# Scan steps as one contiguous product, layer 1's keys and values in pieces between them, context loaded early

### Which function is being tuned?

```python
# layer 0, eight heads of 64
x = residual + mha(layernorm(x), layernorm(ctx), W_qkv, b_qkv, W_o, b_o)
U = (layernorm(x) @ W_in.T + b_in) @ Bmat                 # 64 numbers per token
def step(s, u_t):
    s = silu(s @ A.T) + u_t
    return (s, s)
_, states = scan(step, zeros((B, 64)), U.transpose(1, 0, 2))   # 2048 tokens, in order
x = x + einsum('tbs,sh->bth', states, Cmat) + (program_probs.mean(1) @ W_prog.T + b_prog)[:, None, :]
# layer 1, sixteen heads of 64, on the same context, some keys masked
q, k, v = x @ Wq + bq, ctx @ Wk + bk, ctx @ Wv + bv
x = layernorm(softmax(mask(q k' / 8)) v @ Wo + bo + x)
```

### What does the change do?

- Layer 0 takes its tokens in turns: a tile of 128 is token s of each of a batch's 128 chunks, so its rows in x lie 16 rows apart; x1 is kept in that order, and layer 1 stores to y with the same stride.
- `hu` has, for each batch and each of the 16 turns, 129 columns side by side. A scan step is one product of both batches (2 times 128 contiguous columns) and one activation.
- Context and key bias are loaded during layer 0; the context is transposed before the first step.
- After each step come two of a keys job's four products (16 steps), then one of a values job's four (16 steps); two values jobs are left behind the scan. The part of 64 rows is the first of each half of the values.
- Wq is loaded and split before Wo; only the pads of `kbd` and `v` are zeroed; the flag is set before the last values are kept.

```diff
+def in_turns(x):
+
+    x = x.rearrange("(b c s) d -> b s c d", b=BATCH, s=CHUNK)
+    return lambda tile: x[tile // CHUNK, tile % CHUNK]
+
+
+def in_tiles(x):
+
+    return lambda tile: x[tile * P:(tile + 1) * P, :]
+
...
-            hu=sb("hu", [P, BATCH, 1 + SEQ], F32),
+            hu=sb("hu", [P, BATCH, CHUNK, 1 + CHUNKS], F32),
...
+                    keep["cx"] = cr.enter_context(nc.sbuf_tensor("cx1", [P, 3, D], F32, side="right"))
+                    keep["bk"] = cr.enter_context(nc.sbuf_tensor("bk_col", [P, 2 * KC], F32, side="right"))
                     with ExitStack() as cw:
-                        run_layer(nc, cw, sem, 0, keep, l0, a["x"], scratch,
-                                  [a[w].rearrange("(k p) n -> p k n", p=P) for w in ("Wk", "Wv")])
+                        run_layer(nc, cw, sem, 0, keep, l0, in_turns(a["x"]), in_tiles(scratch),
+                                  [a[w].rearrange("(k p) n -> p k n", p=P) for w in ("Wk", "Wv")], early=a)
...
-                run_layer(nc, cw, sem, 1, keep, l1, scratch, y_dram, gain=(a["gamma"], a["beta"]))
+                run_layer(nc, cw, sem, 1, keep, l1, in_tiles(scratch), in_turns(y_dram), gain=(a["gamma"], a["beta"]))
...
-    jobs += [("values", (g, half)) for half in range(W // D) for g in range(3)]
+    jobs += [("values", (g, half)) for half in range(W // D) for g in (2, 0, 1)]
...
-    JOB_BANKS = 5
-    FIRST_JOB = 4
-
-    def jobs_after(step):
-
-        if step is None:
-            return range((SCAN_STEPS - FIRST_JOB + 1) // 2, len(jobs))
-        n, odd = divmod(step - FIRST_JOB, 2)
-        return [n] if n >= 0 and not odd and n < len(jobs) else []
-
-
-    before = hu[:, :, 0:SEQ].rearrange("p b (c s) -> p b c s", s=CHUNK)
-    state = hu[:, :, 1:1 + SEQ].rearrange("p b (c s) -> p b c s", s=CHUNK)
+    Z, GOODS, FIRST_BANK = 0, 1, 2
+    JOB_BANKS = 8 - FIRST_BANK
+    job_bank = lambda n: bank[FIRST_BANK + n % JOB_BANKS]
+    KEY_STEPS = 2 * U
+    settled_after = ("values", (0, 1))
+
+
+    def pieces_after(step):
+
+        if step < KEY_STEPS:
+            return [(3 + step // 2, k) for k in range(2 * (step % 2), 2 * (step % 2) + 2)]
+        n, k = divmod(step - KEY_STEPS, KC)
+        return [(FIRST_VALUES + n, k)]
+
+    left = [(n, k) for n in range(FIRST_VALUES + (SCAN_STEPS - KEY_STEPS) // KC, len(jobs)) for k in range(KC)]
+
+    state = lambda t: hu[0:STATE, :, t, 1:1 + CHUNKS]
...
-        nc.gpsimd.memset(cx[0:2 * GAP, 2, :], 0.0).then_inc(padded, 1)
+        zero = Chain(pool, zeroed)
+        for e in range(2):
+            off = l1["kbd"][HD * e:HD * e + HD, 0, :, :, KEYS * (1 - e):KEYS * (1 - e) + KEYS]
+            zero.then(nc.gpsimd.memset(off.bitcast(F32), 0.0))
         nc.gpsimd.memset(ones[:], 1.0).then_inc(consts, 1)
-        nc.gpsimd.memset(l1["kbd"][:].bitcast(F32), 0.0).then_inc(zeroed, 1)
-        nc.gpsimd.memset(l1["v"][:].bitcast(F32), 0.0).then_inc(zeroed, 1)
+        pool.wait_ge(consts, 1)
+        for first in (HD, V_LOW + HD):
+            zero.then(nc.gpsimd.memset(l1["v"][:, :, :, first:first + HD].bitcast(F32), 0.0))
+        zero.then(nc.gpsimd.memset(l1["v"][:, :, :, V_REST:VW].bitcast(F32), 0.0))
 
     @block.tensor
     def _(pe):
-        def scan_step(t, s):
-
-            for b in range(BATCH):
-                pe.wait_ge(h_ready, BATCH * s + b + 1)
-                nc.tensor.matmul(bank[b][0:STATE, 0:CHUNKS], aa[:], before[:, b, :, bass.ds(t, 1)],
-                                 start=True, stop=True).then_inc(z_ready, 1)
-
-        def run_job(n):
+        def scan_step(moving, s):
+
+            pe.wait_ge(h_ready, s + 1)
+            nc.tensor.matmul(bank[Z][0:STATE, 0:BATCH * CHUNKS].rearrange("p (b c) -> p b c", b=BATCH), aa[:], moving,
+                             start=True, stop=True).then_inc(z_ready, 1)
+
+        def before(t):
+
+            return hu[:, :, t - 1, 1:1 + CHUNKS] if t else hu[:, :, CHUNK - 1, 0:CHUNKS]
+
+        def piece(n, k):
             kind, i = jobs[n]
-            before = n - JOB_BANKS
-            if before < 3:
-                after(pe, drained, before + 1)
-            elif before < FIRST_VALUES:
-                pe.wait_ge(keys_kept, before - 3 + 1)
+            x = job_bank(n)
+            if k == 0:
+                last_user = n - JOB_BANKS
+                if last_user < 3:
+                    after(pe, drained, last_user + 1)
+                elif last_user < FIRST_VALUES:
+                    pe.wait_ge(keys_kept, last_user - 3 + 1)
+                else:
+                    pe.wait_ge(values_kept, last_user - FIRST_VALUES + 1)
+            if kind == "keys":
+                last = nc.tensor.matmul(x[:, 0:CW], stk[:, k, P * i:P * i + P], ct[:, k, :], start=(k == 0), stop=(k == KC - 1))
             else:
-                pe.wait_ge(values_kept, before - FIRST_VALUES + 1)
-            x = bank[3 + n % JOB_BANKS]
-            if kind == "ctxT":
-                pe.wait_ge(small_in, SMALL)
-                last = context_transposes(nc, x, cx, i, ident)
-            elif kind == "keys":
-                if i == 0:
-                    pe.wait_ge(keep["room_in"], 16 * 2)
-                    pe.wait_ge(drained, after_job["ctxT", 2])
-                for k in range(KC):
-                    last = nc.tensor.matmul(x[:, 0:CW], stk[:, k, P * i:P * i + P], ct[:, k, :],
-                                            start=(k == 0), stop=(k == KC - 1))
-            elif kind == "values":
                 group, part = i
-                for k in range(KC):
-                    tile = context_tile(ct, ct_rest, group, k)
-                    last = nc.tensor.matmul(x[0:tile.shape[1], :], tile, stv[:, k, D * part:D * part + D],
-                                            start=(k == 0), stop=(k == KC - 1))
-            last.then_inc(filled, 1)
-
-
+                tile = context_tile(ct, ct_rest, group, k)
+                last = nc.tensor.matmul(x[0:tile.shape[1], :], tile, stv[:, k, D * part:D * part + D],
+                                        start=(k == 0), stop=(k == KC - 1))
+            if k == KC - 1:
+                last.then_inc(filled, 1)
+
+        pe.wait_ge(keep["cx_in"], EARLY)
+        for n in range(3):
+            context_transposes(nc, job_bank(n), cx, n, ident).then_inc(filled, 1)
+        pe.wait_ge(keep["room_in"], 16 * 2)
         for step in range(SCAN_STEPS):
-            scan_step(step % CHUNK, step)
-            for n in jobs_after(step):
-                run_job(n)
-        for n in jobs_after(None):
-            run_job(n)
-        pe.wait_ge(consts, 1)
-        pe.wait_ge(goods_ready, 1)
-        nc.tensor.matmul(bank[2][0:1, 0:1], good[:], ones[0:STATE, 0:1], start=True, stop=True).then_inc(goods_summed, 1)
+            scan_step(before(step % CHUNK), step)
+            if step == 0:
+                pe.wait_ge(drained, after_job["ctxT", 2])
+            for n, k in pieces_after(step):
+                piece(n, k)
+        for n, k in left:
+            piece(n, k)
+            if jobs[n] == settled_after and k == KC - 1:
+                pe.wait_ge(consts, 1)
+                pe.wait_ge(goods_ready, 1)
+                nc.tensor.matmul(bank[GOODS][0:1, 0:1], good[:], ones[0:STATE, :], start=True, stop=True).then_inc(goods_summed, 1)
         pe.wait_ge(flag_ready, 1)
         unsettled = pe.value_load(flag[0:1, 0:1], min_val=0, max_val=1)
         with pe.If(unsettled > 0):
             with pe.Fori(0, CHUNKS - ROUNDS, 1) as r:
-                with pe.Fori(0, CHUNK, 1) as t:
-                    scan_step(t, r * CHUNK + t + SCAN_STEPS)
+                scan_step(before(0), r * CHUNK + SCAN_STEPS)
+                with pe.Fori(0, CHUNK - 1, 1) as t:
+                    scan_step(hu[:, :, bass.ds(t, 1), 1:1 + CHUNKS], r * CHUNK + t + SCAN_STEPS + 1)
...
     @block.scalar
     def _(act):
-        def scan_step(t, s):
-
-            for b in range(BATCH):
-                act.wait_ge(z_ready, BATCH * s + b + 1)
-                nc.scalar.activation(state[0:STATE, b, :, bass.ds(t, 1)], bank[b][0:STATE, 0:CHUNKS].unsqueeze(2),
-                                     ACT.Silu).then_inc(h_ready, 1)
-
-        act.sem_inc(h_ready, BATCH)
-        def empty_bank(n):
-            kind, i = jobs[n]
+        z = bank[Z][0:STATE, 0:BATCH * CHUNKS].rearrange("p (b c) -> p b c", b=BATCH)
+
+        def scan_step(out, z, s):
+
+            act.wait_ge(z_ready, s + 1)
+            nc.scalar.activation(out, z, ACT.Silu).then_inc(h_ready, 1)
...
         for step in range(SCAN_STEPS):
             if step == SCAN_STEPS - 1:
                 act.wait_ge(ends_kept, 1)
-            scan_step(step % CHUNK, step)
-            for n in jobs_after(step - 1):
-                if n < FIRST_VALUES:
-                    empty_bank(n)
+            scan_step(state(step % CHUNK), z, step)
+            i, odd = divmod(step - 2, 2)
+            if 0 <= i < U:
+                (batch1_keys if odd else batch0_keys)(i)
...
```

(180 more changed lines are left out.)

### Where does the old version spend its time?

How to read it: one execution, slowest core, us unless ns; L and a number is a source line. 1 busy time by engine, 2 the same in 40 slices (tenths; PEclk the granted TensorE clock), 3 DMA queues, 4 the chain that set the end, 5 groups by cost and what they waited for, 6 DMA issues and landing times.

```text
span 1308.2 us, 27774 instructions
## 1 busy us (share of the span) xinstructions
PE 1237.4 (95%) x8395; PEld 1101.0 (84%) x8395; DVE 882.0 (67%) x2882; ACT 743.4 (57%) x2560; POOL 756.8 (58%) x1432
## 2 busy tenths in 40 slices
PE   5869999999999958979999999999999999999996
PEld 3559999999999944449999999999999999999995
DVE  6557777777777621667767767777677677677764
ACT  2447666666666624317566656655666565666662
POOL 5047887887887850004466556645664665466556
PEclk9979999999999978989999999999999999999999
DMA  7033222122121122520011001002100110011000
GB/s 232 1 129 114 66 65 70 61 66 81 50 67 64 49 69 77 103 65 2 1 34 34 10 26 34 26 9 57 49 10 25 34 34 10 26 34 34 10 9 33
DMA packets 44160, 64.32 MB, mean 49 GB/s; under 512 B 14213, under 2 KB 16517, under 8 KB 44013
## 3 DMA queue, kind: packets, MB, share of 16 engines
q1 hardware_dynamic: 38348, 60.32, 15.5%
q10 hardware_dynamic: 5665, 2.22, 0.7%
HBM read 44.49 MB, written 18.04 MB: 48 GB/s over the span
## 4 chain that ended last, share of the span: by engine, by line
PE 55%; POOL 0%; DVE 0%; DMA 0%; ACT 0%; POOLq 0%; issue 0%; SPq 0%
PE bank L176 14%; PE bank L178 14%; PE bank L177 14%; PE bank L994 6%; PE bank L965 2%; PE bank L1005 1%; PE bank L1004 1%; PE bank L958 1%; DMA ring_l<-x_dram 0%; DVE ring_l L1142 0%; POOLq L222 0%; ACT L1067 0%; POOL ring_l L1209 0%; POOL ring_l L1213 0%; ACT probs_l L1067 0%
## 5 line engine op out<-in xcount | busy, mean ns | idle before, releaser
L1184 POOL TENSOR_TENSOR normed_l<-probs_l,inv_l 128x256 f32<-128x256 f32 x384 | 236.4, 616 | 353.2 <-DVE inv_l L1126 347.4
L1067 ACT ACTIVATE probs_l<-bank,least_l 128x154 f32<-128x154 f32 x768 | 291.5, 391 | 6.7 <-DVE least_l L1114 3.3
L1050 ACT ACTIVATE probsT_high_l<-bank 128x384 fp32r<-128x384 f32 x384 | 189.2, 493 | 145.2 <-PE bank L994 144.2
L1130 DVE TENSOR_TENSOR probsT_low_l<-bank,probsT_high_l 128x384 fp32r<-128x384 f32 x384 | 211.4, 550 | 45.7 <-ACT probsT_high_l L1050 44.7
L176 PE MATMUL bank<-xT_high_l,wq_high 128*128 128x256 f32 x768 | 232.8, 303 | 3.7 <-DVE xT_low_l L1099 3.7
L178 PE MATMUL bank<-xT_high_l,wq_low 128*128 128x256 f32 x768 | 217.1, 283 | 0.0
L177 PE MATMUL bank<-xT_low_l,wq_high 128*128 128x256 f32 x768 | 217.0, 283 | 0.0
L1119 DVE CUSTOM_DVE_ANT_0 bank<-bank,mask 128x154 f32<-128x154 f32 x512 | 152.2, 339 | 66.7 <-PE bank L178 66.7
L994 PE MATMUL bank<-ident,normed_l 128*128 128x128 f32 x1152 | 188.1, 272 | 0.0
L176 PE MATMUL bank<-wo_high,catT_high_l 128*128 128x512 f32 x384 | 161.2, 420 | 2.5 <-DVE ring_l L1142 2.5
L994 PEld LDWEIGHTS bank<-ident,normed_l 128*128 128x128 f32 x1152 | 144.5, 140 | 20.4
(11 more groups left out here) (194 smaller groups left out, 2977.9 us busy)
## 6 DMA issues: line engine op xcount, KB each, us to landing
fresh_l<-in_x_dram SPq DMA_DIRECT2D x32, 256.0 KB, 2.7
ring_l<-in_x_dram SPq DMA_DIRECT2D x32, 256.0 KB, 2.9
x_dram<-out_l SPq DMA_DIRECT2D x32, 256.0 KB, 2.0
ring_l<-x_dram SPq DMA_DIRECT2D x32, 256.0 KB, 2.8
y_dram<-ring_l SPq DMA_DIRECT2D x32, 256.0 KB, 2.0
room<-in_W_qkv_dram SPq DMA_DIRECT2D x3, 1024.0 KB, 14.0
room<-in_Wk_dram SPq DMA_DIRECT2D x1, 2048.0 KB, 7.9
room<-in_Wv_dram SPq DMA_DIRECT2D x1, 2048.0 KB, 7.7
```

The source lines that it names most:

```text
L1050: nc.scalar.activation(pt[0][:, n % 2, :, P * j:P * j + P], by_chunk(PT[it.nth % 2], 3), ACT.Copy).then_inc(s["pt_high"], 1)
L1067: last = nc.scalar.activation(probs[:, it.nth % PROBS, SECOND * h:SECOND * h + KEYS], S[it.nth % 2][:, KEYS * h:KEYS * h + KEYS], ACT.Exp, ...
L1130: nc.vector.tensor_tensor(low, by_chunk(PT[it.nth % 2], 3), high.bitcast(F32), ALU.subtract).then_inc(s["pt_split"], 1)
L1184: nc.gpsimd.tensor_tensor(y[:, 0:2 * P].rearrange("p (h k) -> p h k", h=2), mains, by.unsqueeze(2).to_broadcast([P, 2, MAIN]), ALU.mult)
```

### How long did it take before?

| | |
|---|---|
| time, median of 3 | 1308.55 us (1308.46 to 1311.33) |
| profiled execution | 1309.96 us, span 1308.2 us |
| TensorE busy | 1237.4 us (95%) |
| VectorE, GpSimd, ScalarE busy | 882.0, 756.8, 743.4 us |
| TensorE busy, 470 to 510 us | 25.0 of 40 us, granted clock 0.67 and 0.73 |
| TensorE busy, 510 to 550 us | 39.7 of 40 us, granted clock 1.00 |
| TensorE busy, 550 to 590 us | 31.3 of 40 us, granted clock 0.97 and 0.77 |

### What was expected?

TensorE bounds the kernel: scan to 536 us, two values jobs (7.4) to about 543.5, 6.2 idle kept, layer 1 near 550 instead of 572.7; these 22.7 us less 1.2 give 1287.0 us, range 1280 to 1296.

### What happened to the run time?

The kernel now needs 1.6% less time.

The changed kernel took 1288.26 us (median of 4, 1287.88 to 1288.69) against 1309.79 us for the kernel before (median of 4): a ratio of 0.9836, 95% interval 0.9821 to 0.985. The profiled execution took 1288.69 us, span 1286.9 us.

A forecast was written before the change was run, and what follows sets the result against it.

The forecast's parts named there:

- The step: Scan between the layers: a step, now two passes over contiguous columns, takes 0.5 instead of 1.08 us of TensorE.
- the 48 forecast: Scan with its pieces: after a first step ending near 488 us, 15 steps of 1.7 and 16 of 1.42, to 536.
- The scan's chain is not the limit there: Scan before the change: TensorE practically full from about 506 us on, so the chain between steps does not bound it.
- stays hidden: Scan after the change: the longer chain, its 64x256 activation 0.47 us, is covered by pieces of 1.2 or 0.92 us.
- The start: Stage start: early context removes a 7.5 us wait; kbd zeroing and activation table then hold the first step to near 488.
- The end: Ahead of layer 1: TensorE's 6.2 us idle stays, for VectorE's settling test and last values; layer 1 begins near 550.
- The strided rows of x and y: Loads of x and stores of y: with a later start, 1.2 us taken off the 22.7 us gain.
- Its way to a slower kernel: Layer 0 loads, rows 32 KB apart: 2.7 us doubled, exposed in 16 blocks, costs 43 us, about 1330; slower 0.03.

### Why was the prediction right?

**The main cause.** The kernel became 21.5 us faster (1309.79 to 1288.26) because the stage between the layers shrank from 92.0 to 69.3 us, and TensorE, which has work in most of it, sets that stage's length. The largest part is the scan step: with its columns side by side and a piece of other work (two products of a keys job, one of a values job) behind each step it holds TensorE for 0.57 us, where two steps took 2.08 us before. With the columns put back 16 apart, and the rest of the change kept, the kernel took 1303.15 us, 14.9 more; with the context loaded late again 1294.46 us, 6.2 more. The total was forecast at 1287.0 us, 1.3 below. That it came so close is partly luck: two sizes were off in opposite directions, by about 3 and 2.5 us, as told below.

**The step was right in kind and too optimistic in size.** The prediction read 0.27 us for a strided pass of 128 columns and estimated a step at 0.5 us, from the 0.46 us of a contiguous 512-column pass. Measured, a step with strided columns is 0.99 us (in two products or in one), and a contiguous one 0.57 us (0.58 in two products). So side-by-side columns save 0.42 us of TensorE's time a step, not 0.58; the old step's 1.08 held a wait too, of which the next paragraph tells. The new step came out above its 0.5 because the estimate left out what a change between step and piece costs. The pieces show this cost (half a keys job took 1.28 us, a whole one in one go 2.35; a values product over 128 rows 1.06 instead of 0.92); that the step's 0.07 us have the same reason is inferred. The scan and its pieces therefore took 540.2 - 488.9 = 51.3 us from the second step on, not the 48 forecast.

**"The scan's chain is not the limit there" was not the whole of it.** TensorE was shown busy throughout, and that was the argument. But in the trace of before TensorE's weight loads for the second of two steps waited 0.49 and 0.24 us for activations of the first. Two limits lay almost level: strided passes hold TensorE for 0.99 us a step, and the chain (a product, its activation on ScalarE, the next product) put 1.09 us between two steps with nothing in between (506.66 to 507.75). Lifting only one gains nothing or part. Two steps and a keys job took 4.43 us before (506.66 to 511.09), and 4.44 with the new kernel's columns and spreading both undone. With the work spread behind every step and the columns still 16 apart they took 4.54, with the columns side by side and the work behind every second step 4.04, with both 3.70. The whole stage was 84.0 us with both undone, 83.9 with the work spread alone, 78.9 with the columns side by side alone (1297.75 us, 9.5 more than the changed kernel), 69.3 with both. The first three of these hold 1.0, 1.2 and 2.2 us in which the first keys work ran at granted clocks of 0.69, 0.50 and 0.50 instead of 1.00, and the last holds none. The prediction had taken both into its sum (the chain "stays hidden" by the pieces), so this did not cost it anything.

**The start was right.** It put the end of the first step near 488 us, behind the zeroing of `kbd` (layer 1's keys) and the load of ScalarE's activation table; the first activation, which waited for just these, ended at 488.8, in an execution whose stage began 1.3 us later. TensorE's wait of 7.52 us became one of 1.24 us, and undoing the early loads alone cost 6.2 us. The kernel makes ScalarE wait for `kbd` ahead of its first step, although it writes there only after its third; no run moved that wait, and these 1.24 us are the most that it could have given in this trace.

**The end was mis-sized.** The 6.2 us that TensorE idled ahead of layer 1 were kept in the sum; they became 3.7 us. Before, VectorE's last job was the slow scatter of the 64-row values, and the flag of the settling test came behind it; layer 1 began at 572.67:

```profile
568.36 2.37 DVE L830 CAST v<-values_rest 26x256 fp32r<-26x256 f32 x8
570.75 0.14 DVE L855 TENSOR_SCALAR unsettled<-bank 1x1 int32<-1x1 f32 x1
```

Now the flag is set while TensorE still has the last values job, the last job that VectorE empties is one over 128 rows, and layer 1 begins at 551.32, 0.3 us behind it:

```profile
546.95 0.15 DVE L876 TENSOR_SCALAR unsettled<-bank 1x1 int32<-1x1 f32 x1
...
550.32 0.69 DVE L836 TENSOR_TENSOR v<-cx,v 128x512 fp32r<-128x512 f32 x1
```

No run undid this alone, so its share is read from the timelines only. These 2.5 us made up for most of the 3 us that steps and pieces cost beyond the forecast, and the prediction had no reason for that: here it was luck.

**The strided rows of x and y cost nothing that can be seen.** The prediction took 1.2 us off for them and a late start. Loads of x landed in 2.7 us before and after, and the stores of y in 2.0; from layer 1's first product to the end of the span it was 735.5 us before and 735.6 after. Its way to a slower kernel, loads that take twice as long, did not come about.

### What carries over to other kernels?

Where an engine is fed columns that lie apart, look for an order of the tokens that puts them side by side: here it cost only strided rows of whole 2 KB in DRAM, and a step fell from 0.99 to 0.57 us. Before counting on it, look for the second limit just behind the first: here the chain of 1.12 us from one step to the next kept back nearly half of the gain where every other step had no work behind it (4.04 us for two steps and a keys job, between 4.44 and 3.70). TensorE, shown as busy, was waiting here for 0.49 and 0.24 us in two steps; the starts of its weight loads told.

### What did the runs show of the hardware?

- A 32-bit product whose moving columns lie 64 bytes apart takes 0.99 us for 256 columns in two passes, and 0.57 us when they are side by side, changes of weights included. The Trainium skill, Advanced Engine Details and Errata, section SBUF Cachelines, says that SBUF has lines of 16 bytes and that accesses which each fall on another line pay a penalty. The traces here agree: columns of 4 bytes that lie 64 apart cost 0.42 us more in 256. No run used another distance, so where the penalty begins is not shown.
- Writing is touched too: the activation that writes 64x256 numbers took 0.38 us with the columns of a batch side by side and 0.59 us with them 64 bytes apart.
- Whether a step is made of two passes of 256 columns or of four of 128 made no difference to TensorE: 0.57 against 0.58 us contiguous, 0.99 and 0.99 us strided.
- The granted clock shows in the same work: half a keys job took 1.28 us at 1.00 and 2.43 us at 0.50.
